# Last pass of a GNN stack: the chunk epilogue in another order, with two of its steps on ScalarE

## The chip, the cores and the metric

One core of one Trainium2 chip runs the whole program. The metric is the device time of one execution in microseconds, lower is better. The kernel before is shown with three timed runs and one profiled execution.

## The reference, cut to what matters

```python
x = _layernorm(x + _L0_gnn_ref(x, adj, W_in, W_out))            # A_norm @ x @ W, both directions
x = _layernorm(x + _L1_gnn_ref(t, x, adj, alpha, W, b))         # relu of one propagation
x = _layernorm(x + _L2_gnn_ref(x, adj, W0, b0, W1, b1))         # two Chebyshev layers, each with elu
x = _layernorm(x + _L3_gnn_ref(x, adj, beta1, beta2))           # two attention layers

def cheb_conv(x, L, W, b):
    Tx0 = x; out = Tx0 @ W[0]
    Tx1 = L @ x; out = out + Tx1 @ W[1]
    Tx2 = 2.0 * (L @ Tx1) - Tx0; out = out + Tx2 @ W[2]
    return out + b
h = elu(cheb_conv(x, L, W0, b0)); h = elu(cheb_conv(h, L, W1, b1))
```

x is 4096 x 128, adj is 4096 x 4096, all in fp32. The attention that follows needs each row of x divided by its length, so the second Chebyshev layer must leave two things: the layer-normalised rows (x3), and the same rows scaled to unit length and transposed (the keys).

## The kernel before

The program has three stages. First two sweeps over adj for the incoming direction; then six passes over the transposed adj (`KINDS = in, l1, cheb1, cheb2, cheb1, cheb2f`); then two attention layers. The change touches only the sixth pass, `cheb2f`, and its tail.

A pass makes 8 chunks of 512 output nodes, so there are 48 chunks `c`; the last pass is c = 40 to 47. A chunk is a product over eight tiles g = 0 to 7, each of 1 MB of adj. Each tile goes through four steps:

- the DMA queue of SyncE loads it into `raw_ring` (6 slots), once the product of six tiles earlier is done;
- ScalarE rounds it into `high_ring` (L986; 3 slots: `high(T)` waits until the product of tile T-3 is done);
- VectorE subtracts, which gives `low_ring` (L579; `low(T)` waits for `high(T)`);
- TensorE multiplies: 12 matmuls of 512 columns a tile (L427 to L429, `multiply(T)` waits for `low(T)`).

The finishing work of a chunk, its epilogue, is put by hand between the tiles of the next two chunks, and each engine works its own list strictly in order. For a chunk of the last pass the order is the following, where "g of c+1" means after that engine's own work on tile g of the next chunk:

- VectorE `aggregate` (L684, g = 1 of c+1); TensorE `rows` (L452 to L454, g = 1 of c+1);
- VectorE `stage0` (g = 4 of c+1): bias (L752), minimum with 0 into `ns` (L755), maximum with 0 in `rs` (L756);
- ScalarE `elu` (g = 5 of c+1): exp of `ns` (L1003);
- VectorE `stage1` (g = 6 of c+1): exp - 1 + maximum (L774), add the residual `xr` (L778), mean and variance (L659, L665, L668);
- GpSimd: `rstd` (L1158), three small steps, inverse length `rn` (L1171), store of x3 (L1142), then `nz = ys * rn` in four pieces (L1177);
- VectorE `layernorm` (L692, g = 0 of c+2), ScalarE `split_high` (L1013, g = 2 of c+2), VectorE `split_low` (L711, g = 3 of c+2);
- TensorE `columns` (L466, g = 3 of c+2): transposes `nz`, waits for L1177; ScalarE `columns` (L1018, g = 4 of c+2): copies the result into `xt`, waits for TensorE's.

After tile 7 of chunk 47 there are no more products to hide the epilogue, and what is left runs as a tail: the `columns` of 46, the `rows` of 47, stages 0 and 1, layernorm, `columns` of 47. Then ScalarE waits until the last x3 store has landed (`x_stored`) and the attention starts.

Of the kernel before, what the change touches and what calls it, by code (L numbers as in the profile page):

```python
# [5 lines left out]
def build_gnn_stack(nc, x, adj, adj_t, w_in, w_out, alpha, w1t, b1, w2a, b2a, w2b, b2b, beta1, beta2, out):  # L6
# [52 lines left out]
    with ctx:  # L59
# [26 lines left out]
        with ExitStack() as passes_ctx:  # L86
            def sb_a(name, shape, dt=fp32):
                return passes_ctx.enter_context(nc.sbuf_tensor(name, shape, dt))


            low_ring = sb_a("low_ring", [P, RAW, KT, CH], fp32r)
            high_ring = sb_a("high_ring", [P, HIGH, KT, CH], fp32r)
            xt = sb_a("xt", [P, N])
            t1t = sb_a("t1t", [P, N])
            agg_s = sb_a("agg_s", [P, CH])
            rs = sb_a("rs", [P, TPC, D])
            ys = sb_a("ys", [P, TPC, D])
            ns = sb_a("ns", [P, TPC, D])
            nz = sb_a("nz", [P, TPC, D])
            xr = sb_a("xr", [P, 2, TPC, D])  # L100
            w_in_s = sb_a("w_in_s", [P, D])
            w_out_s = sb_a("w_out_s", [P, D])
            w1_s = sb_a("w1_s", [P, D])
            w2_s = sb_a("w2_s", [P, 2, 3, D])
            b1_s = sb_a("b1_s", [P, D])
            b2_s = sb_a("b2_s", [P, 2, D])
            om_a = sb_a("om_a", [P, 1])
            ones = sb_a("ones", [P, 1])
            rowp = sb_a("rowp", [P, 2, NT])
            inv_r = sb_a("inv_r", [P, NT])  # L110
            inv_1 = sb_a("inv_1", [P, NT])
            tmp_a = sb_a("tmp_a", [P, NT])
            tmp_b = sb_a("tmp_b", [P, NT])
            inv_c = sb_a("inv_c", [P, NT // 2])
# [74 lines left out]
        post = sem("post")  # L189
        elu_in = sem("elu_in")  # L190
        elu_out = sem("elu_out")
        var_ready = sem("var_ready")
        rstd_ready = sem("rstd_ready")
        pool_step = sem("pool_step")
# [176 lines left out]
        def _(pe):  # L371
# [97 lines left out]
            for T in range(TILES):  # L469
                c, g = divmod(T, NG)  # L470
                multiply(T)
                if c >= 1 and g == (1 if kind_of(c - 1) in ELU_KINDS else 0):
                    rows(c - 1)
                if c >= 1 and g == 6 and kind_of(c - 1) in XT_KINDS and kind_of(c - 1) != "cheb2f":
                    columns(c - 1)
                if c >= 2 and g == 3 and kind_of(c - 2) == "cheb2f":
                    columns(c - 2)
            columns(CHUNKS - 2)
            rows(CHUNKS - 1)
            columns(CHUNKS - 1)  # L480

            for layer in range(2):
# [79 lines left out]


        SWEEP_STEPS = NO * OT + 4
        POST_STEPS = {"in": 2, "l1": 4, "cheb1": 0, "cheb2": 2, "cheb2f": 6}
        H_STEPS = (3, 6)
        LN_CHUNKS = upto(LN_KINDS, CHUNKS - 1)

# [1 line left out]
        def _(ve):  # L570
# [149 lines left out]
            def stage0(c):  # L720
                p, k = divmod(c, NCH)
                kind = KINDS[p]
                steps = state[0] = Steps(ve, post, post_base(c))
                ve.wait_ge(y_ready, c + 1)
                if kind == "in":
                    for t in range(TPC):
                        tile = k * TPC + t
                        last = nc.vector.scalar_tensor_tensor(
                            rs[:, t, :], psum[:, 2, t * D:(t + 1) * D], inv_r[:, tile:tile + 1],
                            res[:, tile, :], ALU.mult, ALU.add)  # L730
                    last.then_inc(y_used, 1)
                    ve.wait_ge(y_used, c + 1)
                    moments(steps, rs, TPC)
                elif kind == "l1":
                    for t in range(TPC):
                        tile = k * TPC + t
                        last = nc.vector.scalar_tensor_tensor(
                            rs[:, t, :], psum[:, 2, t * D:(t + 1) * D], inv_1[:, tile:tile + 1], b1_s[:, :],
                            ALU.mult, ALU.add)
                    last.then_inc(y_used, 1)  # L740
                    ve.wait_ge(y_used, c + 1)
                    ve.wait_ge(xr_made, k + 1)
                    steps.inc(nc.vector.scalar_tensor_tensor(rs[:, :, :], rs[:, :, :], 0.0, xr[:, k % 2],
                                                             ALU.max, ALU.add))
                    steps.wait()
                    ve.sem_inc(xr_used, 1)
                    moments(steps, rs, TPC)
                    steps.n += 1
                    ve.sem_inc(post, 1)
                else:  # L750
                    bias = b2_s[:, (p - 3) // 2, :].unsqueeze(1).to_broadcast([P, TPC, D])
                    nc.vector.tensor_tensor(rs[:, :, :], psum[:, 2, :].rearrange("p (t d) -> p t d", d=D), bias,  # L752
                                            ALU.add).then_inc(y_used, 1)
                    ve.wait_ge(y_used, c + 1)
                    nc.vector.tensor_scalar(ns[:, :, :], rs[:, :, :], 0.0, None, ALU.min).then_inc(elu_in, 1)  # L755
                    steps.inc(nc.vector.tensor_scalar(rs[:, :, :], rs[:, :, :], 0.0, None, ALU.max))  # L756

            def stage1(c):
                p, k = divmod(c, NCH)
                kind = KINDS[p]  # L760
                steps = state[0]
                if kind in ("in", "l1"):
                    layernorm(c)
                elif kind == "cheb2":
                    steps.wait()
                    ve.wait_ge(elu_out, upto(ELU_KINDS, c))
                    ys_free(c)
                    nc.vector.scalar_tensor_tensor(ys[:, :, :], ns[:, :, :], -1.0, rs[:, :, :],
                                                   ALU.add, ALU.add).then_inc(ys_ready, 1)
                    ve.sem_inc(post, 1)  # L770
                elif kind == "cheb2f":
                    steps.wait()
                    ve.wait_ge(elu_out, upto(ELU_KINDS, c))
                    steps.inc(nc.vector.scalar_tensor_tensor(rs[:, :, :], ns[:, :, :], -1.0, rs[:, :, :],  # L774
                                                             ALU.add, ALU.add))
                    steps.wait()
                    ve.wait_ge(xr_in[k % 2], 16 * (k // 2 + 1))
                    steps.inc(nc.vector.tensor_tensor(rs[:, :, :], rs[:, :, :], xr[:, k % 2], ALU.add))  # L778
                    steps.wait()
                    ve.sem_inc(xr_used, 1)  # L780
                    moments(steps, rs, TPC, mv_free=k)
                    ve.sem_inc(post, 1)

# [156 lines left out]
        def _(act):  # L940
# [58 lines left out]
                    nc.scalar.activation(t1t[:, cut], psum[:, c % 2, :], ACT.Copy).then_inc(agg_act, 1)  # L999

            def elu(c):
                act.wait_ge(elu_in, upto(ELU_KINDS, c))
                nc.scalar.activation(ns[:, :, :], ns[:, :, :], ACT.Exp).then_inc(elu_out, 1)  # L1003

            def split_high(c):
                p, k = divmod(c, NCH)
# [16 lines left out]
            for c in range(CHUNKS):  # L1023
# [4 lines left out]
                for g in range(NG):  # L1028
                    high(NG * c + g)
                    if c >= 2 and kind_of(c - 2) == "cheb2f":  # L1030
                        if g == 2:
                            split_high(c - 2)
                        if g == 4:
                            columns(c - 2)
                    if c >= 2 and g == 0 and kind_of(c - 2) in ("in", "l1", "cheb2"):
                        columns(c - 2)
                    if before is None:
                        continue
                    if g == 1 and before in ACT_KINDS:
                        aggregate(c - 1)  # L1040
                    if g == 3 and before == "cheb1":
                        split_high(c - 1)
                    if g == 5 and before in ELU_KINDS:
                        elu(c - 1)
                    if g == 6 and before in ("in", "l1", "cheb2"):
                        split_high(c - 1)
            split_high(CHUNKS - 2)
            columns(CHUNKS - 2)
            elu(CHUNKS - 1)
            split_high(CHUNKS - 1)  # L1050
            columns(CHUNKS - 1)


# [62 lines left out]
        def _(pool):  # L1116
# [28 lines left out]
            for c in range(CHUNKS):  # L1145
# [15 lines left out]
                if p == 5:  # L1161
# [8 lines left out]
                    pool.wait_ge(pool_step, 3 * k + 3)  # L1170
                    nc.gpsimd.tensor_tensor(rn[:, :], ss[:, :], mhalf[:, :], ALU.pow).then_inc(rn_ready, 1)  # L1171
                    store(c, x3_d)
                    pool.wait_ge(rn_ready, k + 1)

                    pool.wait_ge(x_ready, upto(XT_KINDS, c - 1))
                    for t in range(TPC):
                        last = nc.gpsimd.tensor_scalar(nz[:, t, :], ys[:, t, :], rn[:, t:t + 1], None, ALU.mult)  # L1177
                    last.then_inc(nz_ready, 1)

            for layer in range(2):  # L1180
                R0 = NT * layer
# [99 lines left out]
```

## Time and profile before

| | us |
|---|---|
| runs | 2531.63, 2526.72, 2528.64 (median 2528.64) |
| profiled execution: its own time / its span | 2526.64 / 2525.1 |
| TensorE busy in the span | 2374.9 (94%) |
| VectorE busy | 2104.3 (83%) |
| ScalarE busy | 1556.9 (62%) |
| GpSimd busy | 392.9 (16%) |
| mean DMA rate | 248 GB/s |

The span is that of the recorded instructions; the profiled execution's own time is 1.5 us more. Busy shares are averages over stages with different limits. Rows of a timeline show the start, the duration, engine and line, what is written from what, and in brackets the idle time just before and who ended it.

### The profile page before, as it was taken

The page shows a single profiled execution, that of the slowest core. Times are in us where ns is not written, and L with a number is a line of the kernel's source. Part 1 is how long each engine was busy: PE and PEld are TensorE (multiplying, and loading weights), DVE is VectorE, ACT ScalarE, POOL GpSimd, SP SyncE. Part 2 cuts the span into 40 slices and gives each one's busy share as a digit, 9 for nine tenths or more (in the row PEclk, how much of TensorE's full clock was granted, in tenths as well). Part 3 has the DMA queues.
Part 4 walks back from the last instruction along what each step waited for, and adds up shares of the span by engine and source line. Part 5 has one row for each costly group of instructions (what it writes and reads, how often), then busy time and mean ns, then how long its engine had stood idle before and what let it go on. Part 6 is the DMA issues. An engine that isn't in the chain of part 4 may idle for free. (4 is left out here: it accounts for less than half of the span.)

```text
span 2525.1 us, 35850 instructions
## 1 busy us (share of the span) xinstructions
PE 2374.9 (94%) x12704; PEld 1946.3 (77%) x12704; DVE 2104.3 (83%) x2845; ACT 1556.9 (62%) x1799; POOL 392.9 (16%) x354
## 2 busy tenths in 40 slices
PE   7999999999999999999998689999999599999997
PEld 3444788777788888888877569888888488888886
DVE  6585899999988888888887688888887689999995
ACT  5565677766777766777655356666566366555554
POOL 0000011244200000000265511111111301111111
PEclk9999999999999999999999899999999799999999
DMA  9866799999999989999978634444443444444440
GB/s 377 303 263 267 283 353 355 348 346 356 368 380 377 364 332 342 347 377 377 354 298 307 240 102 143 142 143 143 137 144 125 146 142 143 143 142 144 143 126 13
DMA packets 111506, 627.31 MB, mean 248 GB/s; under 512 B 12832, under 2 KB 15392, under 8 KB 54048
## 3 DMA queue, kind: packets, MB, share of 16 engines
q1 hardware_dynamic: 104304, 610.31, 66.6%
q0 software_dynamic: 4992, 14.69, 1.7%
q8 instruction: 72, 1.18, 0.2%
q10 hardware_dynamic: 2096, 0.79, 0.1%
q14 instruction: 42, 0.34, 0.0%
HBM read 615.25 MB, written 10.49 MB: 248 GB/s over the span
## 5 line engine op out<-in xcount | busy, mean ns | idle before, releaser
L579 DVE TENSOR_TENSOR low_ring<-raw_ring,high_ring 128x2048 fp32r<-128x2048 f32 x384 | 874.4, 2290 | 139.8 <-ACT high_ring L986 135.4
L986 ACT ACTIVATE high_ring<-raw_ring 128x2048 fp32r<-128x2048 f32 x384 | 734.9, 1916 | 262.4 <-PE psum L429 253.1
L427 PE MATMUL psum<-high_ring,xs 128*128 128x512 f32 x1536 | 612.4, 399 | 34.4 <-DVE low_ring L579 34.4
L429 PE MATMUL psum<-high_ring,xs 128*128 128x512 f32 x1536 | 602.6, 392 | 0.0
L428 PE MATMUL psum<-low_ring,xs 128*128 128x512 f32 x1536 | 602.5, 392 | 0.0
L1085 ACT ACTIVATE pt_h<-psum 128x512 fp32r<-128x512 f32 x512 | 295.1, 597 | 351.1 <-PE psum L536 342.5
L494 PE MATMUL psum<-pt_h,xs 128*128 128x256 f32 x2048 | 423.1, 290 | 5.4 <-DVE pt_l L914 4.9
L914 DVE TENSOR_TENSOR pt_l<-psum,pt_h 128x512 fp32r<-128x512 f32 x512 | 341.6, 688 | 94.0 <-ACT pt_h L1085 91.8
L427 PEld LDWEIGHTS psum<-high_ring,xs 128*128 128x128 f32 x1536 | 290.8, 189 | 105.9 <-DVE low_ring L579 37.8
L494 PEld LDWEIGHTS psum<-pt_h,xs 128*128 128x128 f32 x2048 | 334.4, 190 | 21.1 <-DVE pt_l L914 17.6
L429 PEld LDWEIGHTS psum<-high_ring,xs 128*128 128x128 f32 x1536 | 290.6, 189 | 61.7
L428 PEld LDWEIGHTS psum<-low_ring,xs 128*128 128x128 f32 x1536 | 291.2, 190 | 56.8
L515 PE MATMUL psum<-xs,q_h 128*128 128x512 f32 x1024 | 304.5, 420 | 29.7 <-DVE q_l L833 20.5
L901 DVE CUSTOM_DVE_ANT_0 ring<-psum,ring 128x1024 f32<-128x1024 f32 x256 | 312.5, 1221 | 19.2 <-DVE ring L829 15.8
L536 PE MATMUL psum<-ident,ring 128*128 128x128 f32 x2048 | 293.8, 274 | 30.9 <-DVE pt_l L914 30.8
L1075 ACT ACTIVATE ring<-ring,nmx 128x1024 f32<-128x1024 f32 x256 | 294.8, 1152 | 22.3 <-DVE nmx L907 22.3
L494 PE MATMUL psum<-pt_l,xs 128*128 128x256 f32 x1024 | 289.0, 282 | 0.0
L536 PEld LDWEIGHTS psum<-ident,ring 128*128 128x128 f32 x2048 | 236.4, 140 | 62.5 <-DVE pt_l L914 40.7
L1158 POOL TENSOR_TENSOR rstd<-var_s,mhalf 128x4 f32<-128x4 f32 x24 | 70.9, 2954 | 1186.9 <-DVE var_s L668 1186.9
L386 PE MATMUL psum<-ring,xt 128*128 128x512 f32 x512 | 222.1, 596 | 12.7 <-DMA ring<-in_adj_dram 12.7
L515 PEld LDWEIGHTS psum<-xs,q_h 128*128 128x128 f32 x1024 | 177.1, 193 | 58.4 <-DVE q_l L833 21.3
L386 PEld LDWEIGHTS psum<-ring,xt 128*128 128x128 f32 x512 | 97.8, 192 | 135.5 <-issue 121.9
(126 smaller groups left out, 2075.5 us busy)
## 6 DMA issues: line engine op xcount, KB each, us to landing
raw_ring<-in_adj_t_dram SPq DMA_DIRECT2D x384, 1024.0 KB, 4.9
ring<-in_adj_dram SPq DMA_DIRECT2D x256, 512.0 KB, 3.6
ring<-in_adj_dram SPq DMA_DIRECT2D x32, 2048.0 KB, 8.5
x_d<-ys POOLq DMA_DIRECT2D x16, 256.0 KB, 5.9
xr<-x_d POOLq DMA_DIRECT2D x8, 256.0 KB, 4.0
h_d<-hy POOLq DMA_DIRECT2D x16, 128.0 KB, 2.8
hk_d<-hk POOLq DMA_DIRECT2D x16, 128.0 KB, 3.2
xt<-hk_d SPq DMA_DIRECT2D x4, 512.0 KB, 5.7
```

The costliest lines, as they stand in the source:

```text
L386: last = nc.tensor.matmul(psum[:, c, :], x0[:, n * OT + t, :], tile[:, t, c * CH:(c + 1) * CH], start=(n + t == 0), stop=(n == NO - 1 and ...
L427: nc.tensor.matmul(o, x_high, high[:, j, :], start=(u == 0), stop=False)
L428: nc.tensor.matmul(o, x_high, low[:, j, :], start=False, stop=False)
L429: last = nc.tensor.matmul(o, x_low, high[:, j, :], start=False, stop=(u == NT - 1))
L494: last = nc.tensor.matmul(psum[:, 6, 0:PT2], v[:, u, :], probs[:, u, :], start=(u == 0 and v is v_h and probs is pt_h), stop=(u == NT - 1 ...
L515: last = nc.tensor.matmul(psum[:, 2 * (q % 2) + c, :], weights[:, slot, :], part[:, j:j + CH], start=(weights is q_h and part is k_h), sto ...
L536: last = nc.tensor.transpose(psum[:, 4 + w % 2, i * P:(i + 1) * P], ring[:, (tt - 2) % 4, u * P:(u + 1) * P], ident[:, :])
L579: nc.vector.tensor_tensor(flat(low_tile(T)), raw_tile(T), flat(high_tile(T)).bitcast(fp32), ALU.subtract).then_inc(low_made, 1)
L901: nc.vector.tensor_tensor_reduce(out=part, in0=psum[:, b:b + 2, :].rearrange("p b c -> p (b c)"), in1=part, scale=1.0, scalar=-3e38, op0=A ...
L914: nc.vector.tensor_tensor(pt_l[cut], psum[:, 4 + w % 2, :].rearrange("p (u i) -> p u i", i=P), pt_h[cut].bitcast(fp32), ALU.subtract)\
L986: nc.scalar.activation(flat(high_tile(T)), raw_tile(T), ACT.Copy).then_inc(high_made, 1)
L1085: nc.scalar.activation(pt_h[pt_cut(w, tt)], psum[:, 4 + w % 2, :].rearrange("p (u i) -> p u i", i=P), ACT.Copy).then_inc(ev_high, 1)
```

## The change

In the last pass only (`cheb2f`):

- The minimum of the elu moves from VectorE to ScalarE, as relu of -rs, followed by exp of minus that; exp waits for a semaphore of the relu. The two instructions sit where the single exp sat.
- VectorE's maximum and the residual addition become one operation in `stage0`, `rp = max(rs, 0) + xr`, and `stage1` has one operation less.
- The scaling by the inverse length moves from GpSimd (four pieces) to ScalarE (four pieces, `scaled`, at g = 3 of c+2).
- Order: ScalarE's `split_high` at g = 1 instead of 2, its `columns` at g = 7 instead of 4, TensorE's `columns` at g = 4 instead of 3, all of c+2. In the tail TensorE does `rows` of 47 ahead of `columns` of 46.

```diff
@@ TensorE
-                if c >= 2 and g == 3 and kind_of(c - 2) == "cheb2f":
+                if c >= 2 and g == 4 and kind_of(c - 2) == "cheb2f":
                     columns(c - 2)
+            rows(CHUNKS - 1)
             columns(CHUNKS - 2)
-            rows(CHUNKS - 1)
             columns(CHUNKS - 1)
@@ VectorE, stage0
-                    nc.vector.tensor_scalar(ns[:, :, :], rs[:, :, :], 0.0, None, ALU.min).then_inc(elu_in, 1)
-                    steps.inc(nc.vector.tensor_scalar(rs[:, :, :], rs[:, :, :], 0.0, None, ALU.max))
+                    if kind == "cheb2":
+                        nc.vector.tensor_scalar(ns[:, :, :], rs[:, :, :], 0.0, None, ALU.min).then_inc(elu_in, 1)
+                        steps.inc(nc.vector.tensor_scalar(rs[:, :, :], rs[:, :, :], 0.0, None, ALU.max))
+                    else:
+                        ve.wait_ge(xr_in[k % 2], 16 * (k // 2 + 1))
+                        steps.inc(nc.vector.scalar_tensor_tensor(rp[:, :, :], rs[:, :, :], 0.0, xr[:, k % 2],
+                                                                 ALU.max, ALU.add))
@@ VectorE, stage1
-                    steps.inc(nc.vector.scalar_tensor_tensor(rs[:, :, :], ns[:, :, :], -1.0, rs[:, :, :],
+                    ve.sem_inc(xr_used, 1)
+                    steps.inc(nc.vector.scalar_tensor_tensor(rs[:, :, :], ns[:, :, :], -1.0, rp[:, :, :],
                                                              ALU.add, ALU.add))
                     steps.wait()
-                    ve.wait_ge(xr_in[k % 2], 16 * (k // 2 + 1))
-                    steps.inc(nc.vector.tensor_tensor(rs[:, :, :], rs[:, :, :], xr[:, k % 2], ALU.add))
-                    steps.wait()
-                    ve.sem_inc(xr_used, 1)
+                    ve.sem_inc(ns_free, 1)
                     moments(steps, rs, TPC, mv_free=k)
@@ ScalarE
             def elu(c):
-                act.wait_ge(elu_in, upto(ELU_KINDS, c))
-                nc.scalar.activation(ns[:, :, :], ns[:, :, :], ACT.Exp).then_inc(elu_out, 1)
+                if kind_of(c) == "cheb2":
+                    act.wait_ge(elu_in, c % NCH + 1)
+                    nc.scalar.activation(ns[:, :, :], ns[:, :, :], ACT.Exp).then_inc(elu_out, 1)
+                else:
+                    act.wait_ge(y_used, c + 1)
+                    wait_some(act, ns_free, c % NCH)
+                    nc.scalar.activation(ns[:, :, :], rs[:, :, :], ACT.Relu, scale=-1.0).then_inc(elu_neg, 1)
+                    act.wait_ge(elu_neg, c % NCH + 1)
+                    nc.scalar.activation(ns[:, :, :], ns[:, :, :], ACT.Exp, scale=-1.0).then_inc(elu_out, 1)
+
+            def scaled(c):
+                k = c % NCH
+                act.wait_ge(rn_ready, k + 1)
+                act.wait_ge(ys_ready, upto(XT_KINDS, c))
+                wait_some(act, x_ready, upto(XT_KINDS, c - 1))
+                for t in range(TPC):
+                    last = nc.scalar.activation(nz[:, t, :], ys[:, t, :], ACT.Copy, scale=rn[:, t:t + 1])
+                last.then_inc(nz_ready, 1)
...
-                        if g == 2:
+                        if g == 1:
                             split_high(c - 2)
-                        if g == 4:
+                        if g == 3:
+                            scaled(c - 2)
+                        if g == 7:
                             columns(c - 2)
@@ GpSimd
                     store(c, x3_d)
-                    pool.wait_ge(rn_ready, k + 1)
-                    pool.wait_ge(x_ready, upto(XT_KINDS, c - 1))
-                    for t in range(TPC):
-                        last = nc.gpsimd.tensor_scalar(nz[:, t, :], ys[:, t, :], rn[:, t:t + 1], None, ALU.mult)
-                    last.then_inc(nz_ready, 1)
```

In the tail ScalarE also gets `scaled` of 46 after `split_high` of 46 and `scaled` of 47 after `split_high` of 47.

## Rows read from the trace of the kernel before

**Rows 1.** Windows (start:end, length, busy time per engine): fourth pass, then last pass.
```profile
890.00:1040.00 150.00, 150.00 (x748) 126.96 (x747) 127.58 (x86) 101.92 (x67) 0.00 (x0) 1.00 0.90 338
1262.00:1412.00 150.00, 136.47 (x632) 111.20 (x632) 123.73 (x142) 83.14 (x55) 94.03 (x56) 0.95 0.81 304
```

**Rows 2.** Waits from 1262 to 1412 us: total us, times, longest.
```profile
ACT xt L1018 <- PE psum L466: 33.0, 5, 6.6
```

**Rows 3.** Timeline of TensorE: fourth pass, then first and last periods of the last.
```profile
905.52 0.38 PE L452 MATMUL psum<-w_s,xt 128*128 128x128 f32 x2
...
921.82 0.60 PE L466 MATMUL psum<-ident,ys 128*128 128x128 f32 x4
...
930.45 0.38 PE L452 MATMUL psum<-w_s,xt 128*128 128x128 f32 x2
...
1253.88 0.39 PE L427 MATMUL psum<-high_ring,xs 128*128 128x512 f32 x1
...
1272.92 0.79 PE L427 MATMUL psum<-high_ring,xs 128*128 128x512 f32 x1 [2.07 <-DVE low_ring L579]
...
1420.69 0.50 PE L427 MATMUL psum<-high_ring,xs 128*128 128x512 f32 x1 [2.07 <-DVE low_ring L579]
...
1428.33 0.50 PE L427 MATMUL psum<-high_ring,xs 128*128 128x512 f32 x1 [1.91 <-DVE low_ring L579]
```

**Rows 4.** Timeline of GpSimd: inverse length and scaling of chunk 40, in chunk 42.
```profile
1254.03 3.24 POOL L1171 TENSOR_TENSOR rn<-ss,mhalf 128x4 f32<-128x4 f32 x1
...
1258.12 8.63 POOL L1177 TENSOR_SCALAR nz<-ys,rn 128x128 f32<-128x128 f32 x4
```

**Rows 5.** Timeline of chunk 41, from the start of tile 4 to that of tile 7.
```profile
1240.44 0.61 ACT L1003 ACTIVATE ns<-ns 128x512 f32<-128x512 f32 x1
1241.08 0.39 PE L427 MATMUL psum<-high_ring,xs 128*128 128x512 f32 x1
1241.34 1.92 ACT L986 ACTIVATE high_ring<-raw_ring 128x2048 fp32r<-128x2048 f32 x1 [0.29 <-PE psum L429]
...
1245.50 0.68 DVE L774 SCALAR_TENSOR_TENSOR rs<-ns,rs 128x512 f32<-128x512 f32 x1
1246.22 0.69 DVE L778 TENSOR_TENSOR rs<-rs,xr 128x512 f32<-128x512 f32 x1
...
1246.52 0.39 PE L427 MATMUL psum<-high_ring,xs 128*128 128x512 f32 x1
...
1247.07 0.87 DVE L659 BATCH_NORM_STATS2 stats<-rs 128x6 f32<-128x128 f32 x4 [0.16 <-DVE rs L778]
...
1248.63 4.49 DVE L579 TENSOR_TENSOR low_ring<-raw_ring,high_ring 128x2048 fp32r<-128x2048 f32 x2
...
1250.98 0.50 PE L427 MATMUL psum<-high_ring,xs 128*128 128x512 f32 x1 [1.58 <-DVE low_ring L579]
```

**Rows 6.** Groups of ScalarE over the whole span: busy us, mean ns of one.
```profile
L1061 ACT ACTIVATE q_h<-q_f 128x128 fp32r<-128x128 f32 x64 | 19.7, 308 | 37.8 <-POOL q_f L1192 37.8
...
L994 ACT ACTIVATE agg_s<-psum,sc 128x512 f32<-128x512 f32 x8 | 5.5, 690 | 2.8 <-PE psum L429 2.8
...
L963 ACT ACT_TABLE_LOAD x1 | 1.3, 1283 | 23.0 <-issue 23.0
```

**Rows 7.** Windows with TensorE alone: busy us, granted clock, DMA share, GB/s.
```profile
1272.90:1277.90 5.00, 4.98 (x15) 0.66 0.42 179
...
1434.00:1440.00 6.00, 4.93 (x23) 0.50 1.00 405
```

**Rows 8.** Timeline of the tail, VectorE, TensorE and ScalarE.
```profile
1431.44 0.69 DVE L684 SCALAR_TENSOR_TENSOR agg_s<-psum,xt 128x512 f32<-128x512 f32 x1 [1.12 <-issue]
...
1435.98 0.64 PE L452 MATMUL psum<-w_s,xt 128*128 128x128 f32 x2
...
1440.88 0.69 DVE L752 TENSOR_TENSOR rs<-psum,b_s 128x512 f32<-128x512 f32 x1 [8.01 <-PE psum L454]
...
1455.56 2.00 ACT L1104 ACTIVATE xs<-xt 128x1024 fp32r<-128x1024 f32 x2 [1.38 <-DMA x_d<-ys]
```

More of the change, by code:

```diff
@@ L99, in build_gnn_stack @@
             nz = sb_a("nz", [P, TPC, D])
+            rp = sb_a("rp", [P, TPC, D])
             xr = sb_a("xr", [P, 2, TPC, D])
@@ L191, in build_gnn_stack @@
         elu_out = sem("elu_out")
+        elu_neg = sem("elu_neg")
+        ns_free = sem("ns_free")
         var_ready = sem("var_ready")
@@ L564, in build_gnn_stack @@
         SWEEP_STEPS = NO * OT + 4
-        POST_STEPS = {"in": 2, "l1": 4, "cheb1": 0, "cheb2": 2, "cheb2f": 6}
+        POST_STEPS = {"in": 2, "l1": 4, "cheb1": 0, "cheb2": 2, "cheb2f": 5}
         H_STEPS = (3, 6)
@@ L1047, in _ @@
             split_high(CHUNKS - 2)
+            scaled(CHUNKS - 2)
             columns(CHUNKS - 2)
@@ L1050, in _ @@
             split_high(CHUNKS - 1)
+            scaled(CHUNKS - 1)
             columns(CHUNKS - 1)
```

## The prediction, made before the changed kernel ran

> **What bounds the kernel now.** I read the windows by stage first, then the waits of the last pass, then TensorE's timeline, and last the other engines' timelines around each of its gaps.
>
> The windows [rows 1] compare two passes that give TensorE the same work per chunk. In the fourth pass it is busy 150.00 of 150 us. In the last pass it is busy 136.47 of 150, at a granted clock of 0.95. The DMA moved 338 GB/s in the one and 304 in the other, so transfers do not explain the difference. TensorE's timeline [rows 3] gives it per chunk. In the fourth pass `rows` starts at 905.52 and again at 930.45, a period of 24.93 us without a gap. In the last pass the gap of 2.07 before tile 5 recurs six times from 1272.92 to 1420.69, so the period is 147.77 / 5 = 29.55 us. The excess is 4.6 us a chunk, and the reader should ask for its cause.
>
> The waits name it [rows 2]: ScalarE sat 33.0 us in five waits of 6.60 for TensorE's transposes (L466), each standing in its in-order list ahead of `high(5)`. While it waits nothing is rounded, VectorE has nothing to subtract, and TensorE runs dry at tile 5; then everything behind is late and it runs dry again at tile 7 (1.91 in the last period [rows 3]). Is GpSimd's slow scaling behind it? The scaling ran 8.63 us, from 1258.12 to 1266.75 [rows 4]. That is still ahead of the place where TensorE would transpose, after tile 3 of chunk 42: from the start at 1253.88 this is two tiles, `rows` and two more tiles later, 13.6 us, at 1267.5. So within the pass the wait is one of placement: ScalarE's list runs some two tiles ahead of TensorE's, and its `columns` at g = 4 stands ahead of work that TensorE needs soon. Moving it to g = 7 is the edit that pays.
>
> **The new bound in the pass.** Chunk 41 shows what remains, because no epilogue of two chunks back lies in it [rows 5]. Tile 4 starts at 1241.08. ScalarE starts `high(6)` 0.26 later, held by the product of tile 3. VectorE does `low(6)`, then `stage1` from 1245.50, and reaches `low(7)` only at 1248.63; tile 7 starts at 1250.98, 9.90 us after tile 4. TensorE's own work for three tiles is 3 x 2.72 = 8.16 (two take 1246.52 - 1241.08 = 5.44). The loss is 1.74 us, shown as a gap of 1.58.
>
> Applied to chunks 42 to 47 after the change, this chain becomes:
> - `stage1` loses the residual addition L778, 1246.22 - 1245.50 = 0.72: chain -0.72.
> - `elu` becomes two instructions between `high(5)` and `high(6)`. The exp started at 1240.44, 0.64 before tile 4. The relu takes its place (0.61), then exp must wait for its result: an own-engine wait has no row on ScalarE, so I take VectorE's 0.16 of idle before L659 as one end and nothing as the other, and use 0.1. Exp then starts 0.07 after tile 4 and lets `high(6)` in at about 0.58 instead of 0.26: chain +0.32.
> - TensorE's `columns`, now after tile 4, lie inside the three tiles and cover 0.45 of the chain (0.60 shown at 921.82, of which some 0.15 overlaps the next tile): loss -0.45.
>
> The loss is 1.74 - 0.72 + 0.32 - 0.45 = 0.89, say 0.9 us a chunk, and the period 24.93 + 0.9 = 25.85 us instead of 29.55. Its bounds are 0.6, if the relu's extra time is absorbed, and 1.3, if the own-engine wait is nearer 0.5.
>
> In the Trainium skill, "ScalarE: Activation LUTs", section "Rules for kernel authors", relu, max and min belong on VectorE. The trace agrees for this place: the minimum on VectorE lies ahead of idle time, the relu on ScalarE lies in the chain that sets tile 7. With the rule followed the loss would be 0.57 and the total some 2 us less.
>
> **The other edits of the pass, costed at nothing.**
> - `rp = max + xr` replaces minimum and maximum in `stage0`. It has the form of L774 (0.68). VectorE comes from `low(4)` and must wait for `high(5)` anyway; without that cover it would cost 0.68 less the two operations it replaces. The residual is loaded a chunk ahead, so asking for it three tiles earlier costs nothing.
> - `scaled` on ScalarE after `high(3)`: four pieces of 128 columns with a per-row scale. Without that scale such a piece takes 0.308, and 512 columns with it take 0.690 [rows 6]. I take 0.3 to 0.4 each, 1.2 to 1.6 in all. Behind it stand `high(4)`, `low(4)` and `stage0`; tile 4 needs `low(4)` only after `rows` and three tiles, and the delay of `high(4)` is about 0.3. Hidden. Its new wait is for `rn`: GpSimd ended it at 1254.03 + 3.24 = 1257.27, which is 6.3 us after tile 7 started [rows 4, 5]. ScalarE ends `high(3)` 2.8 + 2.7 + 0.3 + 1.9 = 7.7 us after tile 7 started. Spare: 1.4 us.
> - `split_high` at g = 1 waits for `layernorm`, which follows `low(0)`. It holds `high(2)` by about 0.6, but VectorE has its `aggregate` there and needs `high(2)` no earlier. Hidden within 0.1.
> - GpSimd is freed of 8.63 us a chunk that nobody waited for in the pass. Its store of x3 (POOL's queue) keeps its place; its load of the next residual comes earlier into a buffer already free. DMA: 8 tiles of 1 MB and two transfers of 256 KB in 25.85 us ask for about 345 GB/s, close to the 338 of the fourth pass, which did not stall [rows 1].
>
> **The tail.** `rows` of 47 started at 1435.98, behind the transposes that waited for GpSimd's last scaling but one; what it needs, `aggregate`, ended at 1432.13 [rows 8]. It now starts at about 1432.2: -3.8. It ran at the lower clock (0.50 [rows 7]) and took 4.9 until 1440.88. Started 3.8 earlier, after a gap of only 1 us, it may keep the upper clock and take about 2.6: -2.3. Then ScalarE copies the `columns` of 46 and runs the relu ahead of the exp: +0.6. Sum -5.5. From `stage0` on nothing more is gained: the attention starts at 1455.56, released by the landing of the last x3 store [rows 8], and that store follows the same chain of GpSimd as before. The scaling moved to ScalarE ends earlier, but under this transfer. Bounds: -3.2 (lower clock throughout) to -6.1 (no delay for the relu).
>
> **Sum.**
> - Chunk 41: -0.72 + 0.32 = -0.4.
> - Chunks 42 to 47, from the first tile at 1253.88 to tile 7 of chunk 47 at 1428.33: before 174.45; after five periods of 25.85 and one stretch of 24.93 - 2.75 + 0.9 = 23.1: 152.35. That is -22.1.
> - Tail: -5.5.
>
> Together -28.0. From the profiled execution's own time, 2526.64, this gives 2498.6. The median of the runs is 2.0 above that execution, so measured runs may lie about there: I say 2499.5 us.
>
> **Rivals.**
> 1. The clock. Before, TensorE's clock fell to the lower level just after the gap of 2.07 (window from 1272.90, granted 0.66 over 5 us, so 0.34 x 5 = 1.7 us lost [rows 7]; the mean of 0.95 over 150 us [rows 1] makes that about four times), and the later gap swallowed it. In the new schedule TensorE bounds the pass and a fall would cost in full. For it: a gap remains in each chunk. Against it: after the gap of 1.58 in chunk 41 the next tiles ran at the upper level. If each of six chunks pays 1.7, the time is 2509.7. Chance 0.10.
> 2. No gap at tile 7: `high(6)` is not held and the pass runs as the fourth does. Then 6 x 0.9 less, 2494. Chance 0.12.
> 3. The other side: a table load. Exp, copy and identity share one load in the whole span (ACT_TABLE_LOAD once, 1.283 us [rows 6]), but relu appears nowhere before. If relu and exp evicted each other, each chunk would carry two loads between `high(5)` and `high(6)`. Two bare loads are 2.6 us a chunk: 8 x 2.6 = 21 of the 28 gone, 2519. It comes out slower once a switch costs more than 28 / 16 = 1.75 us, that is, as soon as the drain around each load takes over 0.5 us. Chance 0.03. "ScalarE: Activation LUTs" of the Trainium skill, section "Table sets", has relu as filler in every set and puts a switch at about 2.7 us, by which this rival would give about 2541 if the switches happened at all; the single load in the trace agrees that copy, identity and exp share a set, and says nothing of relu.
> 4. Another wait takes the place of the old one: `scaled` stands for `rn` longer than its 1.4 us of spare, as GpSimd's power operation takes 3.24 beside a busy VectorE. If its steps slip 3 us, 1.6 of it holds ScalarE, still under some 3 us of cover ahead of tile 4; it must slip 5 us to show. If it shows with 2 us a chunk, 6 x 2 = 12 of the gain are lost, 2511. Chance 0.05.
>
> The forecast itself has 0.70, with 2496 to 2504 as its own range.
>
> **How the numbers follow.** The profile cannot tell less than about 0.2% (5 us) from no change. The range goes from the second rival, 2494, less 1 for the tail's far bound, to the first, 2509.7: 2493 to 2510, which leaves out rivals 3 and 4 and some spread. Faster 0.96; within 0.2%: 0.02; slower 0.02, the third rival with a costly drain.
>
> **What would show it.** TensorE's `rows` should recur every 25.6 to 26.2 us in the last pass, with one gap of 0.7 to 1.1 before tile 7 and none before tile 5. ScalarE's wait for L466 should be gone, relu at 0.61 and exp should stand between `high(5)` and `high(6)` with no second table load, and the clock should read 1.00. `rows` of 47 should start within 1.5 us of the last tile's end. The prediction is wrong if the gap moves to another tile, if the clock falls in the pass, or if the start of the attention moves less than 25 us.

## The result, and the profile after

| | before | changed |
|---|---|---|
| median (lowest to highest), us | 2527.68 (2526.15 to 2531.63, 4 runs) | 2499.98 (2499.41 to 2502.37, 4 runs) |
| ratio, 95% interval | | 0.9886 (0.9872 to 0.9900) |
| profiled execution's span | 2525.1 | 2500.7 |
| last pass and tail in the profile (below) | 222.62 | 193.92 |

The change is faster by 27.7 us of median. 2499.5 was predicted, in a range of 2493 to 2510.

The last line is the better ruler for everything that follows. It is the stretch from the start of `rows` of chunk 40 (1232.94 before, 1233.80 after) to the first instruction of ScalarE in the attention (1455.56 before [rows 8], 1427.72 after). It holds all that the change touches. The part behind it is the same code, yet took 1069.5 us in the profile before and 1073.0 after, and between 1069 and 1074 in the experiments. That is larger than several of the effects looked for, and no run shows why it varies. In the stretch, the change gained 28.70 us; 28.0 was predicted.

The windows of the changed kernel (window, length, busy us of PE, PEld, DVE, ACT, POOL, granted clock, DMA share, GB/s) answer to [rows 1]:

```profile
890.00:1040.00 150.00, 150.00 (x747) 127.01 (x746) 127.61 (x85) 101.91 (x67) 0.00 (x0) 1.00 0.89 338
1262.00:1402.00 140.00, 136.87 (x672) 113.88 (x671) 125.33 (x137) 98.96 (x86) 48.50 (x35) 1.00 0.89 330
```

The fourth pass is as it was. In the last pass TensorE is busy 97.8% instead of 91.0%, the clock is granted in full, and the DMA moves 330 GB/s instead of 304. In the waits of the same stretch (total, times, longest), ScalarE's wait for the transposes (L466, now L470), 33.0 us before [rows 2], is gone:

```profile
ACT high_ring L993 <- PE psum L433: 31.8, 27, 3.3
DVE low_ring L583 <- ACT high_ring L993: 12.8, 12, 1.5
ACT xs L1039 <- DVE ys L696: 9.1, 5, 1.8
...
PE psum L431 <- DVE low_ring L583: 3.1, 5, 0.6
```

The third line is new: `split_high`, moved to g = 1, waits 1.8 us a chunk for VectorE's layernorm. It costs TensorE nothing, since its only gap is the one before tile 7. A long wait counts only if what stands behind it comes too late.

TensorE's timeline, one period, then tile 7 of chunks 41 and 47, answers to [rows 3]:

```profile
1285.54 0.38 PE L456 MATMUL psum<-w_s,xt 128*128 128x128 f32 x2
...
1293.67 0.39 PE L431 MATMUL psum<-high_ring,xs 128*128 128x512 f32 x1
...
1303.09 0.50 PE L431 MATMUL psum<-high_ring,xs 128*128 128x512 f32 x1 [0.62 <-DVE low_ring L583]
...
1311.39 0.38 PE L456 MATMUL psum<-w_s,xt 128*128 128x128 f32 x2
...
1251.37 0.50 PE L431 MATMUL psum<-high_ring,xs 128*128 128x512 f32 x1 [1.11 <-DVE low_ring L583]
...
1406.68 0.50 PE L431 MATMUL psum<-high_ring,xs 128*128 128x512 f32 x1 [0.63 <-DVE low_ring L583]
```

The period is 25.85 us, with no gap before tile 5 and one of 0.62 before tile 7. What lies between tile 4 (1293.67) and tile 7 (1303.09) is seen in ScalarE's and VectorE's timelines, which answer to [rows 5]:

```profile
1293.03 0.61 ACT L1016 ACTIVATE ns<-rs 128x512 f32<-128x512 f32 x1
1293.67 0.63 ACT L1018 ACTIVATE ns<-ns 128x512 f32<-128x512 f32 x1
1294.21 1.90 ACT L993 ACTIVATE high_ring<-raw_ring 128x2048 fp32r<-128x2048 f32 x1
```

```profile
1296.15 2.29 DVE L583 TENSOR_TENSOR low_ring<-raw_ring,high_ring 128x2048 fp32r<-128x2048 f32 x1 [0.69 <-ACT high_ring L993]
1298.36 0.69 DVE L784 SCALAR_TENSOR_TENSOR rs<-ns,rp 128x512 f32<-128x512 f32 x1
1299.19 0.87 DVE L663 BATCH_NORM_STATS2 stats<-rs 128x6 f32<-128x128 f32 x4 [0.15 <-DVE rs L784]
...
1300.74 4.49 DVE L583 TENSOR_TENSOR low_ring<-raw_ring,high_ring 128x2048 fp32r<-128x2048 f32 x2
```

`high(6)` starts 0.54 after tile 4, held by relu and exp. `stage1` now takes 2.38 (1298.36 to 1300.74) instead of 3.13. And VectorE idles 0.69 before `low(6)`, which an experiment below uses.

### The profile page after: what moved, and what is told of

The parts are those of the page before. It is cut to its first block and busy times, and to the rows that moved or that the text cites. A ratio compares the mean times of both kernels' runs of the same rounds, so it can differ in the third digit from the quotient of the medians.

```text
span 2500.7 us, 35849 instructions
## 1 busy us (share of the span) xinstructions
PE 2366.2 (95%) x12704; PEld 1941.9 (78%) x12704; DVE 2097.4 (84%) x2829; ACT 1571.3 (63%) x1839; POOL 335.4 (13%) x322
## 5 line engine op out<-in xcount | busy, mean ns | idle before, releaser
L431 PE MATMUL psum<-high_ring,xs 128*128 128x512 f32 x1536 | 609.4, 397 | 20.1 <-DVE low_ring L583 20.1
```

What stands on the lines that cost most here:

```text
L431: nc.tensor.matmul(o, x_high, high[:, j, :], start=(u == 0), stop=False)
```

## The experiments

Kernels timed together share their runs of the kernel before. "Stretch" is the one defined above, in each kernel's own profile.

| kernel | median, us | before beside it | ratio (95%) | stretch, us |
|---|---|---|---|---|
| changed | 2499.98 | 2527.68 | 0.9886 (0.9872 to 0.9900) | 193.92 |
| e1_order_only | 2508.25 | 2528.09 | 0.9919 (0.9903 to 0.9936) | 202.51 |
| e2_order_undone | 2520.73 | 2528.09 | 0.9970 (0.9960 to 0.9979) | 215.67 |
| e4_scale_on_gpsimd | 2498.45 | 2528.09 | 0.9881 (0.9865 to 0.9898) | 194.03 |
| e5_tail_order_undone | 2499.15 | 2528.09 | 0.9886 (0.9869 to 0.9902) | 194.76 |
| e3_min_on_vector | 2498.32 | 2529.94 | 0.9872 (0.9856 to 0.9887) | 191.85 |
| e6_sum_after_low5 | 2493.90 | 2529.94 | 0.9856 (0.9841 to 0.9871) | 188.28 |
| e7_sum_and_min | 2492.62 | 2529.94 | 0.9853 (0.9839 to 0.9866) | 187.17 |
| e8_residual_apart | 2509.51 | 2529.94 | 0.9919 (0.9906 to 0.9933) | 200.94 |
| e11_changed_again | 2501.74 | 2529.76 | 0.9888 (0.9871 to 0.9904) | 194.02 |
| e12_sum_min_again | 2491.75 | 2529.76 | 0.9857 (0.9840 to 0.9874) | 186.95 |
| e9_last_store_on_scalar | 2494.06 | 2529.76 | 0.9860 (0.9844 to 0.9877) | 189.65 |
| e10_last_store_first | 2492.94 | 2529.76 | 0.9860 (0.9843 to 0.9876) | 186.72 |

The kernel that was run twice repeats its stretch within 0.22 us (e7, e12), the changed one within 0.10.

**The order alone (e1).** From the kernel before:

```diff
 TensorE
-                if c >= 2 and g == 3 and kind_of(c - 2) == "cheb2f":
+                if c >= 2 and g == 4 and kind_of(c - 2) == "cheb2f":
                     columns(c - 2)
 ScalarE
-                        if g == 4:
+                        if g == 7:
                             columns(c - 2)
```

> The kernel before with two places changed and nothing else: in the last pass TensorE's columns after tile 4 instead of 3, ScalarE's after tile 7 instead of 4. The minimum, the residual addition and the scaling stay where they were. My theory (the place of ScalarE's columns was what stalled the pass): period of rows in the last pass 24.93 + (1.74 - 0.45) = 26.2 us, against 29.55 before and 25.85 in the changed kernel, tail as before; about 20 us under the kernel before. Rival (what pays is the work taken off VectorE and GpSimd): most of the 28 us stays lost, under 8 us gained.

Measured: 2508.25, a gain of 19.8, and 20.1 in the stretch. TensorE's timeline over one period:

```profile
1286.83 0.38 PE L452 MATMUL psum<-w_s,xt 128*128 128x128 f32 x2
...
1304.85 0.50 PE L427 MATMUL psum<-high_ring,xs 128*128 128x512 f32 x1 [1.09 <-DVE low_ring L579]
...
1313.16 0.38 PE L452 MATMUL psum<-w_s,xt 128*128 128x128 f32 x2
```

The period is 26.33 us, the gap before tile 5 is gone, and 1.09 is left before tile 7. Two places in two lists carry 20.1 of the 28.7 us, with every operation on its old engine. The rival, that most of the gain comes from the work taken off, falls. Of the 20.1 us, 19.2 lie between tile 7 of chunk 41 and tile 7 of chunk 47. The other 0.9 lie in the tail, where the clock came back during `rows`: 4.23 us from `rows` to `stage0` instead of 4.90.

**The order undone (e2).** The reverse edit on the changed kernel:

```diff
 TensorE
-                if c >= 2 and g == 4 and kind_of(c - 2) == "cheb2f":
+                if c >= 2 and g == 3 and kind_of(c - 2) == "cheb2f":
                     columns(c - 2)
 ScalarE
-                        if g == 7:
+                        if g == 4:
                             columns(c - 2)
```

> The changed kernel with only the two columns put back (TensorE after tile 3, ScalarE after tile 4); relu, fused residual, scaling on ScalarE and the tail order stay. My theory: ScalarE waits for L466's transposes again, the gap before tile 5 is back at about 2 us, period about 29.5 us, and only the tail's 5.5 and chunk 41's 0.4 are left of the gain: about 6 us under the kernel before. Rival (work taken off): at least 18 us under it.

Measured: 2520.73, 7.4 under the kernel before; 6.95 in the stretch. TensorE's timeline of one chunk, and the wait of ScalarE from 1262 to 1400 us:

```profile
1302.31 0.50 PE L431 MATMUL psum<-high_ring,xs 128*128 128x512 f32 x1 [2.07 <-DVE low_ring L583]
...
1309.87 0.50 PE L431 MATMUL psum<-high_ring,xs 128*128 128x512 f32 x1 [1.57 <-DVE low_ring L583]
```

```profile
ACT xt L1044 <- PE psum L470: 31.8, 5, 6.4
```

The wait is back, and so is the gap of 2.07 in all six chunks, although the scaling is now done in 1.3 us on ScalarE. Within the pass the wait was not one for the data. The gap before tile 7 is 1.5 to 1.6 in three chunks and 0.2 to 0.3 in the other three, where the clock fell after the first gap (granted 0.66 over 5 us from 1272.90) and TensorE itself took the longer time.

**The scaling back on GpSimd (e4).**

```diff
 ScalarE
-                        if g == 3:
-                            scaled(c - 2)
...
-            scaled(CHUNKS - 2)
...
-            scaled(CHUNKS - 1)
 GpSimd
                     store(c, x3_d)
+                    pool.wait_ge(rn_ready, k + 1)
+                    pool.wait_ge(x_ready, upto(XT_KINDS, c - 1))
+                    for t in range(TPC):
+                        last = nc.gpsimd.tensor_scalar(nz[:, t, :], ys[:, t, :], rn[:, t:t + 1], None, ALU.mult)
+                    last.then_inc(nz_ready, 1)
```

> The changed kernel with the scaling by the inverse length back on GpSimd in four pieces, order as in the changed kernel. My theory: in the pass the scaling ends some 6 us ahead of the transposes in either place, so the period stays 25.85; in the tail rows of 47 now run ahead of the transposes of 46, and the scaling of 47 ends under the landing of the last store: within 1 us of the changed kernel. Rival (GpSimd's 8.6 us beside VectorE slow VectorE or hold the chain): 6 us or more slower than the changed kernel.

Measured: 2498.45, ratio 0.9881 beside 0.9886; stretch 194.03 beside 193.92. GpSimd's scaling, then TensorE's transposes and tile 7:

```profile
1284.51 8.50 POOL L1202 TENSOR_SCALAR nz<-ys,rn 128x128 f32<-128x128 f32 x4
```

```profile
1296.60 0.60 PE L470 MATMUL psum<-ident,nz 128*128 128x128 f32 x4
...
1303.30 0.50 PE L431 MATMUL psum<-high_ring,xs 128*128 128x512 f32 x1 [0.63 <-DVE low_ring L583]
```

The scaling ends at 1293.01, 3.6 us before the transposes start, and the gap before tile 7 is the same 0.63. Moving 8.5 us of work a chunk from GpSimd to 1.3 us on ScalarE was worth nothing that shows. The margin was 3.6 us and not the 6 that I had expected.

**The tail's order undone (e5).**

```diff
-            rows(CHUNKS - 1)
             columns(CHUNKS - 2)
+            rows(CHUNKS - 1)
             columns(CHUNKS - 1)
```

> The changed kernel with columns of 46 ahead of rows of 47 in the tail again. The scaling of 46 on ScalarE ends about 0.4 us after aggregate of 47, and the transposes take 0.6: rows of 47 start about 1 us later, 1 us slower than the changed kernel, because the quicker scaling has taken most of the 3.8 us wait by itself. Rival (the order gives the tail's gain): 3 to 6 us slower.

Measured: stretch 0.84 longer (194.76); the timed runs do not resolve it (0.9886 in both). TensorE's transposes of 46:

```profile
1410.59 0.66 PE L470 MATMUL psum<-ident,nz 128*128 128x128 f32 x4 [1.28 <-ACT nz L1028]
```

They wait 1.28 for ScalarE's scaling. In the kernel before they waited 3.72 for GpSimd's:

```profile
1435.07 1.12 PE L466 MATMUL psum<-ident,nz 128*128 128x128 f32 x4 [3.72 <-POOL nz L1177]
```

So in the tail the quick scaling and the order are two cures of one wait: with either alone (e4, e5) nearly all is gained. With neither (e1) the wait of 3.72 stays, and from tile 7 of 47 to the attention the tail takes 26.31 us, beside 27.23 before and 21.04 in the changed kernel.

**The minimum on VectorE (e3).**

```diff
 VectorE, stage0
+                    nc.vector.tensor_scalar(ns[:, :, :], rs[:, :, :], 0.0, None, ALU.min).then_inc(elu_in, 1)
 ScalarE, elu, in place of relu, wait and exp
+                    act.wait_ge(elu_in, upto(ELU_KINDS, c))
+                    nc.scalar.activation(ns[:, :, :], ns[:, :, :], ACT.Exp).then_inc(elu_out, 1)
```

> The changed kernel with the elu's minimum on VectorE again (stage0 then has three operations) and one exp on ScalarE. My theory: the relu stands in the chain from tile 4 to tile 7; without it high(6) starts 0.26 us after tile 4 instead of 0.54, so 0.28 less in each of seven chunks and 0.6 in the tail: 2 to 3 us faster than the changed kernel. Rival (ScalarE has room, VectorE is the fuller engine): 0.4 us a chunk slower, 2 to 3 us slower.

Measured: stretch 191.85, 2.07 shorter than the changed kernel. Tile 7:

```profile
1301.87 0.50 PE L431 MATMUL psum<-high_ring,xs 128*128 128x512 f32 x1 [0.36 <-DVE low_ring L583]
```

The gap falls from 0.63 to 0.36. The timed ratio, 0.9872 beside 0.9886, leans the same way, but the intervals overlap. So the relu relieves VectorE, the fuller engine, and still costs 0.27 us a chunk, because on ScalarE it stands in the chain that sets tile 7. From tile 7 of 47 to the attention, taking it away gained 0.27, not the 0.6 that I had expected.

**The residual as an operation of its own (e8).**

```diff
 VectorE, stage0
-                        steps.inc(nc.vector.scalar_tensor_tensor(rp[:, :, :], rs[:, :, :], 0.0, xr[:, k % 2],
-                                                                 ALU.max, ALU.add))
+                        steps.inc(nc.vector.tensor_scalar(rp[:, :, :], rs[:, :, :], 0.0, None, ALU.max))
 VectorE, stage1, behind the sum
+                    ve.wait_ge(xr_in[k % 2], 16 * (k // 2 + 1))
+                    steps.inc(nc.vector.tensor_tensor(rs[:, :, :], rs[:, :, :], xr[:, k % 2], ALU.add))
+                    steps.wait()
```

> The changed kernel with the residual addition as an operation of its own in stage1 again (stage0 then only takes the maximum). My theory: 0.72 us more in the chain to tile 7 in each of seven chunks and 0.7 in the tail: gap before tile 7 about 1.35, 5 to 6 us slower than the changed kernel. Rival (VectorE has slack, the operation hides): within 1 us of it.

Measured: stretch 200.94, 7.0 longer; the timed ratio is 0.9919 (0.9906 to 0.9933), clear of the changed kernel's. VectorE in `stage1`, and tile 7:

```profile
1299.35 0.69 DVE L781 SCALAR_TENSOR_TENSOR rs<-ns,rp 128x512 f32<-128x512 f32 x1
1300.07 0.69 DVE L785 TENSOR_TENSOR rs<-rs,xr 128x512 f32<-128x512 f32 x1
1301.02 0.87 DVE L663 BATCH_NORM_STATS2 stats<-rs 128x6 f32<-128x128 f32 x4 [0.26 <-DVE rs L785]
```

```profile
1304.92 0.50 PE L431 MATMUL psum<-high_ring,xs 128*128 128x512 f32 x1 [1.46 <-DVE low_ring L583]
```

The gap is 1.46, 0.84 more: 0.72 for the operation and 0.12 more of own-engine wait behind it (0.95 from L785 to L663, where L784 to L663 took 0.83). Seven chunks make 6.0 of the 7.0 us, and the tail makes 1.05 where I had expected 0.7. Expected 5 to 6, measured 7; the direction and the place hold.

**The sum under the idle time (e6).** On the changed kernel:

```diff
+            def elu_sum(c):
+                steps = state[0]
+                steps.wait()
+                ve.wait_ge(elu_out, upto(ELU_KINDS, c))
+                ve.sem_inc(xr_used, 1)
+                steps.inc(nc.vector.scalar_tensor_tensor(rs[:, :, :], ns[:, :, :], -1.0, rp[:, :, :],
+                                                         ALU.add, ALU.add))
...
+                    if g == 5 and before == "cheb2f":
+                        elu_sum(c - 1)
```

> The changed kernel with exp - 1 + rp put right after low(5) on VectorE instead of after low(6), the moments stay after low(6). My theory: before low(6) VectorE idles 0.7 to 0.8 us for high(6) anyway, so the operation (0.85 with its wait) goes under that idle time and the chain to low(7) shortens by about 0.8: gap before tile 7 from 0.63 to under 0.1, seven chunks, 5 to 6 us faster than the changed kernel. Rival (VectorE's total work per chunk or the transfers bound the pass): under 1.5 us faster.

Measured: stretch 188.28, 5.64 shorter than the changed kernel. VectorE's timeline from tile 5 to tile 7:

```profile
1292.25 2.29 DVE L583 TENSOR_TENSOR low_ring<-raw_ring,high_ring 128x2048 fp32r<-128x2048 f32 x1 [1.46 <-ACT high_ring L999]
1294.46 0.69 DVE L772 SCALAR_TENSOR_TENSOR rs<-ns,rp 128x512 f32<-128x512 f32 x1
1295.24 2.29 DVE L583 TENSOR_TENSOR low_ring<-raw_ring,high_ring 128x2048 fp32r<-128x2048 f32 x1
1297.45 0.86 DVE L663 BATCH_NORM_STATS2 stats<-rs 128x6 f32<-128x128 f32 x4
```

The sum (L772) fills the idle time and `low(6)` follows without a bracket. TensorE's gap before tile 7 is gone in chunks 42 to 47, and 0.27 of it is left in chunk 41. Nothing was taken off any engine.

**Both (e7, and again as e12).** The edits of e3 and e6 together.

> Both at once: exp - 1 + rp after low(5), and the minimum on VectorE. My theory: the two aim at the same 0.95 us a chunk, which the first has nearly used up; low(6) then starts when the sum is done, not when high(6) is; so 0 to 1 us faster than the sum alone, mostly in the tail (0.6). Rival (the gains add): 2 us or more faster than the sum alone.

> exp - 1 + rp after low(5) and the minimum on VectorE, the same kernel as before, beside the changed kernel: 6 to 7 us under it (the gap of 0.95 us in six chunks and of 1.2 in chunk 41, and 0.6 of the tail).

Measured: stretches 187.17 and 186.95, 1.1 to 1.3 under e6, a little over the 0 to 1 expected and under the 2.07 that e3 gave by itself: the two largely share one loss. Against the changed kernel e12 is 7.07 under in the stretch, just above the 6 to 7 expected. The window of e12 in the last pass (as above):

```profile
1262.00:1380.00 118.00, 118.00 (x580) 99.23 (x579) 110.97 (x132) 84.39 (x69) 46.00 (x33) 1.00 0.96 356
```

TensorE is busy all the time, as in the fourth pass. This version and e10 below are the fastest that were run: 2491.75 here, ratio 0.9857 (0.9840 to 0.9874) to the kernel before, beside 2501.74 of the changed kernel timed together with it (e11). Their profiled spans differ by 11.1 us. Of these, 7.1 lie in the stretch and 4.0 behind it, where the code is the same.

> The changed kernel itself, once more, so that the others of this call have it beside them on the same chip: 27 to 29 us under the kernel before.

Measured: 2501.74, 28.0 under the kernel before.

**The last store on another queue (e9).** On e12:

```diff
 ScalarE, tail, ahead of split_high(CHUNKS - 1)
+            act.wait_ge(ys_ready, upto(XT_KINDS, CHUNKS - 1))
+            act.dma_start(x3_d[N - CH:N, :].rearrange("(t p) d -> p t d", p=P), ys[:, :, :]).then_inc(x_last, 16)
 GpSimd
-                    store(c, x3_d)
+                    if c < CHUNKS - 1:
+                        store(c, x3_d)
```

> As e12, with the x3 store of chunk 47 alone moved from GpSimd's DMA queue to ScalarE's, issued as soon as the layernorm is done. My theory: from stage0 of 47 on, the tail is set by the landing of this store, and ScalarE waits 3.1 us for it after its last copy into xt; the store is issued 0.9 us earlier and from another queue, so the wait shrinks by 0.9 to 3.1 and the time with it: 1 to 3 us under e12. Rival (the copies into xt and the splits behind them set the start of the attention): within 0.5 us of e12.

Measured: stretch 189.65, 2.7 longer than e12, against an expected gain; 2494.06 beside 2491.75, not resolved by the runs. The timeline of ScalarE in e9, then of GpSimd and ScalarE in e12:

```profile
1412.62 0.41 ACTq L1084 DMA_DIRECT2D x_d<-ys  x1
...
1422.41 2.00 ACT L1141 ACTIVATE xs<-xt 128x1024 fp32r<-128x1024 f32 x2 [5.74 <-DMA x_d<-ys]
```

```profile
1414.15 0.83 POOL L1175 DMA_DIRECT2D x_d<-ys  x1
...
1420.39 2.00 ACT L1137 ACTIVATE xs<-xt 128x1024 fp32r<-128x1024 f32 x2 [3.09 <-DMA x_d<-ys]
```

The store was issued earlier after the layernorm and landed later: 9.8 us from issue to the attention's start instead of 6.2. In both kernels the attention's first loads were under way. The attention moved with the store, which confirms that the landing sets its start; why the store took longer stays open.

**The last store first (e10).** On e12, the store of chunk 47 ahead of the four operations for the inverse length:

```diff
 GpSimd
                     pool.wait_ge(rstd_ready, upto(LN_KINDS, c))
+                    if c == CHUNKS - 1:
+                        store(c, x3_d)
...
-                    store(c, x3_d)
+                    if c < CHUNKS - 1:
+                        store(c, x3_d)
```

> As e12, with the x3 store of chunk 47 issued by GpSimd ahead of the four operations for the inverse length instead of behind them. My theory: the store goes out about 0.8 us earlier, lands as much earlier, and the scaling, now 0.8 later, still ends under it: 0.5 to 1 us under e12. Rival: no difference, or 0.8 us slower if the scaling is the path.

Measured: stretch 186.72, 0.23 under e12; 2492.94 beside 2491.75. ScalarE's timeline:

```profile
1416.10 1.28 ACT L1031 ACTIVATE nz<-ys,rn 128x128 f32<-128x128 f32 x4 [2.70 <-POOL rn L1206]
...
1419.65 2.00 ACT L1137 ACTIVATE xs<-xt 128x1024 fp32r<-128x1024 f32 x2 [0.48 <-DMA x_d<-ys]
```

The expected times both missed. GpSimd's timeline in e10:

```profile
1413.31 0.80 POOL L1175 DMA_DIRECT2D x_d<-ys  x1 [1.72 <-DVE ys L696]
```

Ahead of the inverse length, the store has to wait 1.72 us for the layernorm. Counted from the start of the variance (L672), it left after 3.01 us instead of 3.35: 0.3 sooner and not 0.8. The inverse length stood behind it, so the scaling started after 5.80 us instead of 3.42: 2.4 later and not 0.8. ScalarE's wait for the store shrank from 3.09 to 0.48, but the first query of the attention then came 5.5 us after this point instead of 4.6. The rival is right: there is nothing to win, the two ways are level within a microsecond.

## Why the prediction was right

Chunk by chunk, against its own terms:

- *The wait is one of placement.* Shown both ways, by e1 (20.1 of the 28.7 us with the order alone) and e2 (all but 6.95 lost without it). The new place of `split_high` was not run by itself.
- *The chain from tile 4 to tile 7.* `stage1` shorter by 0.75 (3.13 to 2.38; 0.72 said). `high(6)` started 0.54 after tile 4 (0.58 said). The unseen own-engine wait between relu and exp was 0.03: 1293.03 + 0.61 to 1293.67 (0.1 taken). The transposes cover 0.49 of the chain: the gap is 1.11 in chunk 41, which has none, and 0.62 later (0.45 said). Loss per chunk 25.85 - 24.93 = 0.92 (0.9 said). e8 puts the residual addition back and e3 takes the relu away, 0.84 and 0.27 a chunk (0.72 and 0.32 said).
- *Chunk 41.* From `rows` to tile 7, 1250.98 - 1232.94 = 18.04 before, 1251.37 - 1233.80 = 17.57 after: -0.47 (-0.4 said).
- *Six periods.* From tile 7 of 41 to tile 7 of 47, 1428.33 - 1250.98 = 177.35 before, 1406.68 - 1251.37 = 155.31 after: -22.04 (-22.1 said).
- *The spare of `scaled`.* The inverse length and the four pieces in the changed kernel's timelines:

```profile
1305.98 3.39 POOL L1201 TENSOR_TENSOR rn<-ss,mhalf 128x4 f32<-128x4 f32 x1
```

```profile
1310.75 1.27 ACT L1028 ACTIVATE nz<-ys,rn 128x128 f32<-128x128 f32 x4
```

`rn` was done at 1309.37 and used at 1310.75: 1.38 of spare, 1.4 said; the pieces took 1.27, 1.2 to 1.6 said. Rival 4 did not occur.
- *The clock, rival 1.* 1.00 in the pass, with gaps of 0.62. It did not occur, nor in e8 with gaps of 1.46 (1.00 from 1262 to 1400). In the kernel before it fell after four of the six gaps of 2.07, as the prediction had worked out from the mean, and in e2 after three of six.
- *No gap, rival 2.* The gap of 0.62 stayed. e12 then made this state by other means, 7.1 us below the changed kernel.
- *The table load, rival 3.* Still one in the span of the changed kernel:

```profile
L970 ACT ACT_TABLE_LOAD x1 | 1.3, 1283 | 23.0 <-issue 23.0
```

Relu, exp and copy share it, so rival 3 did not occur. That agrees with "ScalarE: Activation LUTs" of the Trainium skill, section "Table sets", which has relu in every set. Its rule that relu and min belong on VectorE (section "Rules for kernel authors") is borne out by e3 in the stretch, 2.07 us; the prediction had put that at some 2.

**The step that missed: the tail.** From tile 7 of 47 to the attention, 1455.56 - 1428.33 = 27.23 before and 1427.72 - 1406.68 = 21.04 after: -6.19, where -5.5 was said with -6.1 as the far bound. The timelines of the tail, TensorE and VectorE:

```profile
1410.54 0.49 PE L456 MATMUL psum<-w_s,xt 128*128 128x128 f32 x2 [0.84 <-DVE agg_s L688]
```

```profile
1413.52 0.69 DVE L756 TENSOR_TENSOR rs<-psum,b_s 128x512 f32<-128x512 f32 x1 [2.44 <-PE psum L458]
...
1418.14 0.17 DVE L672 TENSOR_SCALAR var_s<-mv 128x4 f32<-128x4 f32 x1
```

`rows` started 3.79 earlier after tile 7 (3.8 said) and kept the upper clock, 2.98 to `stage0` instead of 4.90 (-1.9; -2.3 said). The step that failed is what follows: "+0.6 for the copy and the relu", and "From `stage0` on nothing more is gained". VectorE's timeline before, then ScalarE's and VectorE's after:

```profile
1442.80 0.69 DVE L774 SCALAR_TENSOR_TENSOR rs<-ns,rs 128x512 f32<-128x512 f32 x1 [0.43 <-ACT ns L1003]
1443.53 0.69 DVE L778 TENSOR_TENSOR rs<-rs,xr 128x512 f32<-128x512 f32 x1
...
1445.80 0.17 DVE L668 TENSOR_SCALAR var_s<-mv 128x4 f32<-128x4 f32 x1
```

```profile
1414.45 0.62 ACT L1016 ACTIVATE ns<-rs 128x512 f32<-128x512 f32 x1
...
1415.87 0.69 DVE L784 SCALAR_TENSOR_TENSOR rs<-ns,rp 128x512 f32<-128x512 f32 x1 [0.94 <-ACT ns L1018]
```

I had counted what delays the exp and forgotten that the residual addition leaves this chain too. From the start of `stage0` to the sum it took 2.35 (1413.52 to 1415.87) instead of 1.92 (1440.88 to 1442.80), so the copy and the relu cost 0.43, not 0.6. The residual addition, 1443.53 - 1442.80 = 0.73, is gone. Together `stage0` to variance took 4.62 instead of 4.92, so -0.30 where +0.6 stood in the sum. From there to the attention it took 9.58 instead of 9.76. The sum -3.79 - 1.92 - 0.30 - 0.18 is the -6.19.

The stretch thus gained 0.47 + 22.04 + 6.19 = 28.70, where 0.4 + 22.1 + 5.5 was said. That the median of the runs lies within 0.5 us of the forecast is in part luck, since the part behind the stretch alone varies by 5 us. Of the edits, the order of two steps made 20.1 of it (e1), the fused residual 7.0 (e8), and the minimum on ScalarE took 2.1 back (e3). The remaining 3.7 fall to the scaling and the tail's order between them. That is a remainder: no run takes both off the changed kernel.

## What to carry to other kernels

When an engine works a hand-written list in order, look first for what stands in the list behind a waiting instruction; where the data are ready and the consumer merely comes too early, move the consumer. Then price each operation by whether it lies in the chain between two products or under idle time: the same sum cost 0.8 us after `low(6)` and nothing after `low(5)`, and an operation taken off the fuller engine can lengthen the chain. Where the rest of a program varies by more than the effect, measure from one event to another in the profile.

## What the runs showed of the hardware

- The last store of 256 KB, issued beside the attention's first loads, needed 9.8 us from issue to its waiter from ScalarE's queue (e9, one execution), and 6.2 to 6.4 from GpSimd's (kernel before, changed kernel, e10, e12).
- GpSimd's power operation on 128 x 4 numbers took 3.05 to 3.39 us beside a busy VectorE and 1.03 in the tail beside an idle one, with or without the scaling on the same engine; the four scaling pieces took 8.5 us in the pass and 2.35 in the tail of the kernel before.
- A short own-engine wait differs: 0.03 us between two ScalarE instructions (changed kernel). On VectorE ahead of the mean and variance it was 0.15 where one semaphore is counted up in between, and 0.26 where two are (e8).
- TensorE's granted clock read 0.66 or 0.67 over the 5 us after four of the six gaps of 2.07 in the kernel before and after three of six in e2. It read 1.00 with gaps of 1.09 (e1) and of 1.46 (e8).
